# Split the two 127-row x transfers and reorder the five engine programs of a pipelined 16-step block

### What is the reference?

```python
c  = zX * lap_x(x) + zY * lap_y(x) + zR * x * (1 - x)      # reflecting edges
x1 = x + (gelu(c @ Wfc.T + b_fc) @ Wpj.T + b_pj)           # weights fake-quantized, with LoRA
z  = layernorm(x1 + relu(x1 @ W1[l] + b1[l]) @ W2[l] + b2[l]) * gamma[l] + beta[l]
out = x1 + attention(z, 16 heads) + moe_top2(z, 8 experts)
```

### What was edited?

The transfers of 127 rows (into `up` and into `dn`) are each split into one of 112 rows and one of 15 rows; a step then has nine x transfers in place of seven, all issued in the same loop, and the wait of GpSimd counts nine. All places of the five tables are given new values, and so the order of the units within each program is another one; some loads and units move to another period against the rest of their step. The same transfers, matmuls and elementwise operations remain. The tables are cut here to some of their lines.

```diff
--- before.py
+++ after.py
 QK_LOADS = 16 * 2 * len(Q_PART)
+X_LOADS = 9
 
...
 PE_AT = {
-    **places("S", [24.98, 25.37, 26.51, 26.96, 28.29, 31.33, 31.49, 31.78, 33.5, 34.15, 34.48, 34.96, 36.94, 38.26, 39.3, 39.55]),
-    **places("MR", [31.23, 33.75, 39.02, 43.46]),
-    **places("ST", [31.89, 32.38, 34.48, 36.77, 37.01, 37.48, 38.99, 39.68, 39.92, 40.27, 40.63, 43.08, 44.45, 44.49, 44.65, 46.27]),
...
-    **places("CT", [0.3]),
...
-    **places("XT", [7.49]),
-    **places("A1", [7.85]),
-    **places("A2", [9.55]),
-    **places("ZT", [14.3]),
-    **places("QK", [16.66, 17.09]),
...
-    **places("MB", [23.8]),
-    **places("ME", [23.8, 25.43, 27.67, 28.3, 29.08, 29.48, 31.77, 36.57]),
+    **places("S", [27.89, 28.8, 29.23, 29.32, 29.97, 30.47, 31.69, 31.75, 32.0, 33.47, 34.42, 34.8, 36.54, 37.77, 38.54, 39.92]),
+    **places("MR", [31.08, 35.38, 39.44, 43.64]),
+    **places("ST", [32.34, 33.36, 35.46, 36.69, 38.84, 39.67, 39.76, 41.72, 42.26, 42.34, 43.11, 43.59, 45.77, 45.9, 46.28, 46.37]),
...
+    **places("CT", [-0.16]),
...
+    **places("XT", [6.52]),
+    **places("A1", [8.72]),
+    **places("A2", [9.95]),
+    **places("ZT", [13.36]),
+    **places("QK", [15.21, 16.08]),
...
+    **places("MB", [25.13]),
+    **places("ME", [25.24, 26.09, 26.15, 26.25, 27.62, 28.56, 30.04, 34.34]),
 }
 ACT_AT = {
-    **places("W", [-4.66]),
-    **places("CT", [-0.72]),
...
-    **places("XT", [7.16]),
-    **places("A1", [7.94]),
-    **places("LZ", [12.01]),
-    **places("ZT", [12.65]),
-    **places("ZH", [13.23]),
-    **places("QH", [16.0, 17.62]),
...
+    **places("W", [-7.03]),
+    **places("CT", [-0.93]),
...
+    **places("XT", [5.93]),
+    **places("A1", [8.63]),
+    **places("LZ", [10.87]),
+    **places("ZT", [10.95]),
+    **places("ZH", [11.47]),
+    **places("QH", [14.02, 15.61]),
...
 }
 DVE_AT = {
...
-    **places("ST", [-0.71]),
...
-    **places("X1", [7.07]),
...
-    **places("Y", [10.64]),
-    **places("BN", [10.74]),
...
-    **places("LN", [12.78, 13.15, 13.25, 13.46]),
-    **places("NB", [13.59]),
...
-    **places("V", [18.08, 18.37]),
...
-    **places("MA", [24.73, 26.33, 28.44, 29.59, 30.14, 30.38, 32.06, 37.01]),
-    **places("MZ", [24.9, 26.67, 29.33, 29.8, 30.51, 31.54, 32.7, 38.33]),
...
+    **places("ST", [1.34]),
...
+    **places("X1", [8.29]),
...
+    **places("Y", [10.0]),
+    **places("BN", [10.11]),
...
+    **places("LN", [10.71, 11.0, 11.65, 12.05]),
+    **places("NB", [12.34]),
...
+    **places("V", [20.53, 21.85]),
...
+    **places("MA", [25.31, 26.42, 26.74, 27.54, 28.1, 31.55, 33.24, 37.27]),
+    **places("MZ", [25.31, 26.75, 27.75, 28.38, 28.59, 33.03, 33.73, 37.31]),
 }
 POOL_AT = {
-    **places("SU", [-2.44]),
-    **places("MU", [-1.21]),
-    **places("LS", [0.77]),
-    **places("HL", [4.93, 5.42, 9.34, 10.73]),
-    **places("X2", [11.42]),
-    **places("WX", [11.13]),
-    **places("ZL", [15.86]),
-    **places("QM", [19.08, 20.41]),
-    **places("AA", [44.78, 47.1, 53.12, 55.18]),
+    **places("SU", [-1.37]),
+    **places("MU", [-1.09]),
+    **places("LS", [0.49]),
+    **places("HL", [4.67, 5.38, 9.65, 11.4]),
+    **places("X2", [14.6]),
+    **places("WX", [11.65]),
+    **places("ZL", [15.76]),
+    **places("QM", [18.82, 18.94]),
+    **places("AA", [47.24, 50.73, 53.88, 57.56]),
 }
 SP_AT = {
-    **places("X", [-6.27]),
-    **places("LG", [-5.53]),
-    **places("WP", [13.99, 15.61]),
-    **places("RP", [19.25]),
-    **places("OUT", [49.47]),
+    **places("X", [-8.93]),
+    **places("LG", [1.31]),
+    **places("WP", [18.34, 18.82]),
+    **places("RP", [25.82]),
+    **places("OUT", [56.96]),
 }
 
 FIRST_ONLY = ("HI", "LO", "LR", "BX", "WX", "SEL")
         @block.sync
         def _(sp):
             def load_x(s):
-                sp.dma_start(x[:, s % 2, :, 1:D + 1], a["x"][s].rearrange("(t p) d -> p t d", p=P)).then_inc(x_loaded, 16)
+
+
                 xs = a["x"][s]
-                sp.dma_start(up[1:P, 0], xs[0:P - 1]).then_inc(x_loaded, 16)
-                sp.dma_start(up[0:1, 0], xs[1:2]).then_inc(x_loaded, 16)
-                sp.dma_start(up[:, 1], xs[P - 1:2 * P - 1]).then_inc(x_loaded, 16)
-                sp.dma_start(dn[:, 0], xs[1:P + 1]).then_inc(x_loaded, 16)
-                sp.dma_start(dn[0:P - 1, 1], xs[P + 1:2 * P]).then_inc(x_loaded, 16)
-                sp.dma_start(dn[P - 1:P, 1], xs[2 * P - 2:2 * P - 1]).then_inc(x_loaded, 16)
+                for dst, src in ((x[:, s % 2, :, 1:D + 1], xs.rearrange("(t p) d -> p t d", p=P)),
+                                 (up[16:P, 0], xs[15:P - 1]), (up[1:16, 0], xs[0:15]), (up[0:1, 0], xs[1:2]),
+                                 (up[:, 1], xs[P - 1:2 * P - 1]),
+                                 (dn[:, 0], xs[1:P + 1]),
+                                 (dn[0:P - 16, 1], xs[P + 1:2 * P - 15]), (dn[P - 16:P - 1, 1], xs[2 * P - 15:2 * P]),
+                                 (dn[P - 1:P, 1], xs[2 * P - 2:2 * P - 1])):
+                    sp.dma_start(dst, src).then_inc(x_loaded, 16)
 
             def languages(s):
                 lang = sp.value_load(a["itok_B_0_8"].rearrange("(o n) -> o n", o=1)[:, s:s + 1], min_val=0, max_val=L - 1)
@@ -537,7 +540,7 @@
             def unit(s, kind, i):
                 xi = x[:, s % 2, :, 1:D + 1]
                 if kind == "SU":
-                    pool.wait_ge(x_loaded, 16 * 7 * (s + 1))
+                    pool.wait_ge(x_loaded, 16 * X_LOADS * (s + 1))
                     xs = x[:, s % 2]
                     nc.gpsimd.tensor_copy(xs[:, :, 0:1], xs[:, :, 2:3])
                     nc.gpsimd.tensor_copy(xs[:, :, D + 1:D + 2], xs[:, :, D - 1:D]).then_inc(p_step, 1)
```

More of the change, by code:

```diff
@@ L62 @@
 PE_AT = {
-    **places("S", [24.98, 25.37, 26.51, 26.96, 28.29, 31.33, 31.49, 31.78, 33.5, 34.15, 34.48, 34.96, 36.94, 38.26, 39.3, 39.55]),
-    **places("MR", [31.23, 33.75, 39.02, 43.46]),
-    **places("ST", [31.89, 32.38, 34.48, 36.77, 37.01, 37.48, 38.99, 39.68, 39.92, 40.27, 40.63, 43.08, 44.45, 44.49, 44.65, 46.27]),
-    **places("PV", [37.57, 40.5, 44.59, 47.81]),
-    **places("TB", [39.02, 44.01, 47.11, 50.17]),
-    **places("CT", [0.3]),
-    **places("FC", [2.39, 3.68, 3.92, 4.22]),
@@ L70 @@
-    **places("PJ", [4.24, 4.81, 5.67, 6.09]),
-    **places("XT", [7.49]),
-    **places("A1", [7.85]),
-    **places("A2", [9.55]),
-    **places("ZT", [14.3]),
-    **places("QK", [16.66, 17.09]),
-    **places("V", [17.18, 19.59]),
-    **places("CB", [23.42]),
-    **places("MB", [23.8]),
-    **places("ME", [23.8, 25.43, 27.67, 28.3, 29.08, 29.48, 31.77, 36.57]),
+    **places("S", [27.89, 28.8, 29.23, 29.32, 29.97, 30.47, 31.69, 31.75, 32.0, 33.47, 34.42, 34.8, 36.54, 37.77, 38.54, 39.92]),
@@ new lines @@
+    **places("MR", [31.08, 35.38, 39.44, 43.64]),
+    **places("ST", [32.34, 33.36, 35.46, 36.69, 38.84, 39.67, 39.76, 41.72, 42.26, 42.34, 43.11, 43.59, 45.77, 45.9, 46.28, 46.37]),
+    **places("PV", [38.24, 42.53, 45.77, 49.03]),
+    **places("TB", [39.57, 45.15, 47.22, 52.59]),
+    **places("CT", [-0.16]),
+    **places("FC", [1.86, 2.27, 2.84, 5.16]),
+    **places("PJ", [5.35, 5.38, 5.48, 5.51]),
+    **places("XT", [6.52]),
+    **places("A1", [8.72]),
+    **places("A2", [9.95]),
+    **places("ZT", [13.36]),
@@ L80 @@
+    **places("QK", [15.21, 16.08]),
+    **places("V", [16.2, 18.92]),
+    **places("CB", [23.01]),
+    **places("MB", [25.13]),
+    **places("ME", [25.24, 26.09, 26.15, 26.25, 27.62, 28.56, 30.04, 34.34]),
 }
 ACT_AT = {
-    **places("W", [-4.66]),
-    **places("CT", [-0.72]),
-    **places("GE", [1.64, 1.91, 2.01, 2.79]),
-    **places("HI", [5.57]),
-    **places("XT", [7.16]),
-    **places("A1", [7.94]),
-    **places("LZ", [12.01]),
-    **places("ZT", [12.65]),
-    **places("ZH", [13.23]),
@@ L91 @@
-    **places("QH", [16.0, 17.62]),
[L92 to L96, removed]
+    **places("W", [-7.03]),
+    **places("CT", [-0.93]),
+    **places("GE", [2.06, 2.36, 2.63, 4.17]),
+    **places("HI", [1.45]),
+    **places("XT", [5.93]),
+    **places("A1", [8.63]),
@@ L97 @@
+    **places("LZ", [10.87]),
+    **places("ZT", [10.95]),
+    **places("ZH", [11.47]),
+    **places("QH", [14.02, 15.61]),
+    **places("GX", [21.25]),
+    **places("CB", [23.31]),
+    **places("CR", [28.58, 34.5, 40.82, 42.72]),
+    **places("EX", [32.9, 33.18, 36.45, 36.88, 38.98, 39.31, 39.96, 41.3, 41.57, 41.76, 42.31, 42.44, 43.84, 43.97, 44.08, 44.56]),
+    **places("OV", [37.69, 41.95, 43.98, 48.01]),
 }
 DVE_AT = {
-    **places("MX", [25.86, 26.19, 26.7, 27.27, 27.98, 30.61, 31.61, 32.42, 33.82, 34.25, 34.29, 35.19, 38.48, 39.53, 39.66, 39.76]),
@@ L100 @@
-    **places("NS", [28.9, 33.73, 38.38, 40.96]),
-    **places("NO", [40.8, 45.75, 49.75, 51.08]),
-    **places("ST", [-0.71]),
-    **places("CT", [0.83]),
-    **places("LO", [2.18]),
-    **places("HH", [3.89, 4.19, 4.46, 4.68]),
-    **places("X1", [7.07]),
-    **places("LR", [5.91]),
-    **places("XT", [7.66]),
-    **places("RS", [10.09]),
```

(39 more changed lines are left out.)

### Where does the old version spend its time?

How to read it: one execution, slowest core, us unless ns; L and a number is a source line. 1 busy time by engine, 2 the same in 40 slices (tenths; PEclk the granted TensorE clock), 3 DMA queues, 4 the chain that set the end, 5 groups by cost and what they waited for, 6 DMA issues and landing times.

```text
span 902.0 us, 16733 instructions
## 1 busy us (share of the span) xinstructions
PE 775.3 (86%) x5700; PEld 610.0 (68%) x5700; DVE 593.2 (66%) x1562; ACT 477.7 (53%) x901; POOL 377.7 (42%) x431
## 2 busy tenths in 40 slices
PE   4775789898988979797997979798997979799876
PEld 2665668685867758585876758585776858587543
DVE  5664686666775757666685757667585766577644
ACT  1243246475636556464645646464655547475626
POOL 1356354352617255362706345261716445270301
PEclk9785899998998989899998989899999999999979
DMA  4520617162351607154161717244161715333420
GB/s 146 150 52 8 128 25 131 28 119 53 76 89 42 113 24 131 40 97 74 57 99 34 129 25 122 50 84 82 41 114 33 128 32 107 64 72 48 87 31 24
DMA packets 83467, 67.43 MB, mean 75 GB/s; under 512 B 28268, under 2 KB 76712, under 8 KB 83384
## 3 DMA queue, kind: packets, MB, share of 16 engines
q1 hardware_dynamic: 83384, 66.37, 37.4%
HBM read 49.56 MB, written 16.78 MB: 74 GB/s over the span
## 4 chain that ended last, share of the span: by engine, by line
PE 51%; issue 25%; DVE 7%; ACT 6%; POOL 5%; SPq 3%; DMA 3%; POOLq 0%; ACTq 0%; DVEq 0%
PE bank L610 45%; PE bank L712 4%; POOL dn L546 2%; DMA ks<-qk_parts 2%; ACT y L867 2%; DVE nm L1016 2%; PE bank L705 2%; ACT pts L909 1%; SPq L460 1%; ACT act_h L835 1%; DVE acc L1145 1%; POOL acc L600 1%; DMA bv_bc<-in_L_ffn_b_gate 1%; DVE ks L1058 1%; SPq L423 1%
## 5 line engine op out<-in xcount | busy, mean ns | idle before, releaser
L1016 DVE TENSOR_REDUCE nm<-bank 128x2 f32<-128x512 f32 x256 | 173.1, 686 | 155.9 <-PE bank L610 155.3
L909 ACT ACTIVATE pts<-bank 128x512 f32<-128x512 f32 x256 | 144.2, 598 | 96.7 <-PE bank L610 94.8
L610 PE MATMUL bank<-wex_h,z_h 128*128 128x512 f32 x256 | 116.3, 454 | 1.6 <-DVE acc L1160 1.6
L610 PE MATMUL bank<-ks,qs 96*128 96x256 bf16 x512 | 98.5, 294 | 13.6 <-DMA ks<-qk_parts 12.4
L610 PE MATMUL bank<-wex_l,z_h 128*128 128x512 f32 x256 | 105.3, 411 | 0.0
L610 PE MATMUL bank<-wex_h,z_l 128*128 128x512 f32 x256 | 104.8, 409 | 0.0
L610 PE MATMUL bank<-qs,ks 104*128 104x256 bf16 x512 | 91.4, 275 | 1.9 <-ACT qs L905 1.3
L905 ACT ACTIVATE qs<-bank 8x1024 bf16<-8x1024 f32 x64 | 65.0, 1016 | 50.4 <-PE bank L610 49.3
L571 POOL TENSOR_TENSOR hid_l<-gel,hid_h 128x512 fp32r<-128x512 f32 x64 | 82.8, 1294 | 19.5 <-DVE hid_h L1065 19.5
L1065 DVE CAST hid_h<-gel 128x512 fp32r<-128x512 f32 x64 | 66.3, 1036 | 31.8 <-ACT gel L843 31.6
L542 POOL COPY x<-x 128x2 f32<-128x2 f32 x16 | 4.0, 249 | 189.2 <-DMA dn<-in_x 188.4
(11 more groups left out here) (175 smaller groups left out, 1966.2 us busy)
## 6 DMA issues: line engine op xcount, KB each, us to landing
qk_parts<-qk_parts_sb SPq DMA_DIRECT2D x64, 192.0 KB, 2.3
qs<-qk_parts SPq DMA_DIRECT2D x96, 128.0 KB, 4.3
ks<-qk_parts SPq DMA_DIRECT2D x96, 128.0 KB, 7.4
x<-in_x SPq DMA_DIRECT2D x16, 256.0 KB
wraw<-in_L_cond_W SPq DMA_DIRECT2D x64, 64.0 KB, 2.4
out<-acc SPq DMA_DIRECT2D x16, 256.0 KB, 2.4
up<-in_x SPq DMA_DIRECT2D x16, 128.0 KB
dn<-in_x SPq DMA_DIRECT2D x16, 128.0 KB
```

Of the source, the lines that this page charges most:

```text
L610: return pe.matmul(o, l, r, start=start, stop=stop)
L909: nc.scalar.activation(pts[:, (H * s + i) % PTS].rearrange("p a b -> p (a b)"), banks[BANK[s, ("ST", i)]][:], ACT.Exp).then_inc(pts_ready, 1)
L1016: nc.vector.tensor_reduce(nm[:, g % 2, :, q], banks[BANK[s, ("S", i)]][:].rearrange("p (q k) -> p q k", q=NT), AX.X, ALU.max, negate=True) ...
```

### What were the times without the change?

| what | value |
|---|---|
| time, median of 3 runs | 905.77 us (905.62 to 907.14) |
| profiled execution | 903.81 us, its span 902.0 us |
| TensorE busy | 775.3 us (86%) |
| VectorE busy | 593.2 us (66%) |
| ScalarE busy | 477.7 us (53%) |
| GpSimd busy | 377.7 us (42%) |
| DMA queue of the kernel | 66.37 MB, 37.4% of 16 engines' span |
| TensorE busy from 400 to 500 us | 89.25 of 100 us, granted clock 0.93 |

### What was predicted before the run?

The prediction took TensorE, busy nine tenths of a 51 us step, to lose mostly one wait, for ScalarE's normalization behind late x: 905.8 - 70.1 = 835.7 us, plus 12 us given back, makes 848 us, range 828 to 880.

### Did it help?

Faster: a run takes 12.4% less time than it did.

The changed kernel takes 791.44 us (791.03 to 793.92) against 905.69 us before; the ratio is 0.8756 with a 95% interval of 0.871 to 0.8802. That is 114 us faster. The forecast was 848 us, 828 to 880: the direction holds, the gain is twice as large as forecast. The spans of the two profiled executions are 902.0 and 789.9 us.

The account below looks back on a forecast made before the run.

Parts of the forecast that it names:

- The cause: Steady part: late x transfers reach TensorE's transposes of the normalized rows through ScalarE's in-order program; 70.1 us in 15 waits.
- 127 rows not spread over the DMA engines: Transfers behind the two of 127 rows take 7.3 and 5.4 us to issue; splitting removes about 12 us per load.
- The sum: Whole kernel: 905.8 - 70.1 = 835.7 us if TensorE's whole wait goes, plus 12 us given back, makes 848 us.
- the 12 us: TensorE: given back for the next waits of a denser TensorE, about as much as the score operands cost before.
- The new order: x is issued ahead of the score operands' reads; with the split this should clear GpSimd's wait for x, 188.4 us.
- the slower side (at 948 us): x loads hold back the score operands' reads; each of 15 steps pays 7.5 us, not 4.7; about 948 us, chance 0.06.

### Why was the prediction right in its direction and too small?

**The cause was right, for most of the gain.** The forecast said that the late x transfers reach TensorE through ScalarE's order: GpSimd's sums wait for x, ScalarE's pass over x waits for GpSimd, the normalization waits behind that pass, and the transposes on TensorE wait for it. With only the two 127-row transfers split, TensorE's wait for the normalization fell from 70.1 to 11.6 us and the kernel from 901.5 to 820.0 us. This is the main cause of the measured gain: the split alone takes off 81.5 us of the 110 us between 901.5 us, the kernel before as measured beside it, and 791.4 us (the 114 us of the result are against 905.7 us, an earlier measurement of the same kernel).

**127 rows not spread over the DMA engines: supported.** The forecast read the slow issue behind each transfer of 127 rows as a sign that these rows are not spread. In the kernel before, 0.08 of the 16 DMA engines were busy (1.3 of them) while such rows were under way, and the one-row transfers behind them took 7.3 and 5.4 us to issue; after the split the same one-row transfers take about 0.4 us. The Trainium skill, page "DMA: Bandwidth & Descriptors", section "Why a DMA increments its semaphore by 16 and not by 1", says that a transfer uses the largest number of engines up to 16 that divides the outermost sizes of both its sides, and lists 127 partitions as one engine. The trace agrees, with its 1.3 engines. By this rule, as an estimate, 112 rows take 16 engines and 15 rows 15; no run here shows these two counts by themselves. Part of the 7.3 us goes with the reads of the score operands, which stood in front of x: with the new order and no split, where x goes first, the same issue took 2.8 us and the second 4.9 us. With the split alone, and so with the reads still in front, it took about 0.4 us: without the 127 rows there is no such delay.

**The sum was the step that failed.** It took the wait's 70.1 us off 905.8 us, gave 12 us back for new waits, counted nothing for the matmuls, and came to 848 us where 791.4 were measured. Two of its terms were off, the 12 us and the clock that it put at nothing without a reason. On the profiled executions:

- TensorE's idle time fell by 79.4 us where 58 had been counted. The wait for the normalization fell by 64.7 us (70.1 to 5.4), and no new wait took its place: the 12 us that were given back did not come, the wait for the score operands (12.4 us) went as well, and in the steady part TensorE is busy for 100 of 100 us.
- TensorE's busy time fell by 32.7 us where 0 had been counted. Some 26 us of it is the clock: after each idle stretch of about 5 us the granted clock stood near 0.5 for the next microseconds, and the transposes of y had a median of 421 ns before and 272 ns after. When the wait was kept and filled with idle matmuls, the useful matmuls were 26.4 us shorter and the kernel 17 us faster in spite of 288 more of them; with the split alone they were 26.3 us shorter. The other 6 us came with the new order, at nearly the same mean clock (0.971 and 0.973), and what they are stays open. The profile before had shown the clock: a granted clock of 0.93 in a stretch in which TensorE was busy for nine tenths.

Together 112.1 us, the difference of the two spans. Had the sum taken the wait off, given nothing back and priced the half clock, it would have been 905.8 - 70.1 - 26.4 = 809 us, the last term as measured; still above the 791.4 us. The sum had no term for what the new order brings beside the wait, the score operands' 12.4 us and the 6 us of busy time.

**The new order: half right.** The forecast had the earlier x load help to clear GpSimd's wait. GpSimd's wait, 188.4 us before, is 55.8 us with the split alone and gone with the earlier x load besides, but that brings no time. With the split and SyncE's new program alone the kernel took 833.7 us, 14 us more than with the split alone, as the reads of the score operands come later (TensorE waits 23.3 us for them, 13.6 with the split alone); this is the mechanism that the forecast had named for the slower side (at 948 us), at a small price. With the order and no split the kernel took 923.4 us, about 2% slower than before: the store issued behind the 127-row transfers landed in 12.9 us instead of 2.6, VectorE waited 107.1 us for stores, and TensorE 85.6 us for VectorE. This path the forecast did not have. All five programs in the new order and the split together take 28.5 us off the split alone. By the two profiles, 21.0 of that is idle time of TensorE (68.3 to 47.3 us) and 6.4 its busy time (749.0 to 742.6 us); the wait for the score operands (13.6 us) is gone, and the wait for y falls by 6.2 us. Which places of the tables do it stays open.

### What carries over to other kernels?

A wait that makes TensorE idle for some microseconds, here about 5 in each step, can cost twice, once as idle time and once as matmuls at the lower granted clock behind it; look at the clock in the windows behind the wait and price both. Where a transfer is slow to issue, look at the share of busy DMA engines in that stretch; where it is about one engine, try splitting the transfer in front, as here 127 rows into 112 and 15. An order of programs made for fast transfers can be a loss with slow ones, so the parts of such a change are to be measured apart before either is credited.

### What did the runs show of the hardware?

- A one-row transfer behind one of 127 rows took 7.3 us to issue on SyncE's queue where the reads of the score operands stood in front, 2.8 us where they did not, and about 0.4 us behind one of 15 rows.
- A 256 KB store issued behind the 127-row transfers landed after 12.9 us (median), and after 2.6 us where they were split. In these runs the price of a badly spread transfer was paid by what was issued behind it.
- Behind an idle stretch of 5.2 us the mean granted clock was 0.53 for the next four microseconds of busy TensorE, and 1.00 for the four behind them. With matmuls of no use in that stretch and an idle rest of 0.97 us, the transposes behind it had a median of 273 ns instead of 421; it is 272 in the kernel after.
